# Image seeds without empty matmuls, merged statistics matmuls, pair-interleaved sums and a reordered prologue in a normalise-and-convolve kernel

## The diff under test

- The matmuls on zeros inside the units are gone. Eight of them on `ps_y` and two on `ps_x`, now 128 rows deep, run once in the prologue; `seed` waits for the joining operation that read its banks last.
- The sums and the sums of squares lie in one tile, `moments`. One step per unit, at stream 4, adds up the squares of unit u+2 and the sums of unit u+3, by two matmuls on 64 columns each. Before there were two steps, at streams 1 and 6.
- `eo` and `part` are laid out as [N, 2], and the joining operations and seeds walk the columns outermost and the two PSUM banks innermost.
- On ScalarE and VectorE the operations of a unit are ordered anew.
- In the prologue the points and the weights are loaded from GpSimd's queue, the filter's scaling is VectorE's, a small identity serves the first transposition, the first mean comes before the last third of the filter matmuls, and `sums(1)`, `squares(1)` and `sums(2)` move, so that the first convolution now stands behind the statistics matmuls of units 1 and 2.
- The last unit's eight stores are issued by SyncE and ScalarE, four each.

```diff
-        xsum = sb("xsum", [128, PER], fp32)
-        ssq = sb("ssq", [128, PER], fp32)
+
+        moments = sb("moments", [128, 2 * PER], fp32)
+        ssq = moments[:, 0:PER]
+        xsum = moments[:, PER:2 * PER]
...
-        eo = sb("eo", [128, 2, N], fp32)
-        part = sb("part", [128, 2, 2, N], fp32)
+        eo = sb("eo", [128, N, 2], fp32)
+        part = sb("part", [128, 2, N, 2], fp32)
...
-        zeros = sb("zeros", [1, 128 + N], fp16)
+        zeros = sb("zeros", [128, 512], fp16)
...
-        mean_ps = ps_stat[:, 0:PER]
-        var_ps = ps_stat[:, PER:2 * PER]
+        var_ps = ps_stat[:, 0:PER]
+        mean_ps = ps_stat[:, PER:2 * PER]
...
+        def mean_fold(u):
+            return (1, 3)[u] if isinstance(u, int) and u < 2 else u + 2
+
+        def var_fold(u):
+            return 2 if isinstance(u, int) and u == 0 else u + 3
+
+        def put(queue, u, par, m, g):
+            queue.dma_start(dram_rows(out, u, m, g),
+                            result[32 * g:32 * g + 32, par, PLANE * m:PLANE * (m + 1)].rearrange(
+                                "c (n w) -> c n w", w=SIDE)).then_inc(stored[par], DMA)
+
+        def last_store(queue, first):
+
+            queue.wait_ge(combined, OUTS * UNITS)
+            for m in range(PER):
+                for g in (first, first + 2):
+                    put(queue, UNITS - 1, (UNITS - 1) % 2, m, g)
...
         def pair_of(t):
-            return t[:, :, 0:N]
+            return t[:, :, 0:N].rearrange("p k n -> p n k")
 
 
         def two_phases(flat, k):
-            return flat.rearrange("p (n k) -> p k n", k=4)[:, k::2, :]
+            return flat.rearrange("p (n k) -> p n k", k=4)[:, :, k::2]
...
+            last_store(sp, 0)
...
+            def seed(u, r, k, first=False):
+
+                if first:
+                    act.wait_ge(marked, k + 1)
+                else:
+                    act.wait_ge(combined, OUTS * (u - 1) + (3, 5)[k])
                 photo = xraw[:, PER * r:PER * (r + 1), :].rearrange("p m n -> p (m n)")
-                act.activation(pair_of((ps_x, ps_y)[k]).rearrange("p k n -> p n k"),
-                               two_phases(photo, k).rearrange("p k n -> p n k"),
+                act.activation(pair_of((ps_x, ps_y)[k]), two_phases(photo, k),
                                ACT.Copy, scale=scales[:, 2:3]).then_inc(seeded, 1)
...
             def step(u, h, nth, nxt, stats, early, first=False, second=False):
                 a = 1 - h % 2
                 if nxt:
                     high(u + 1, a, *BATCHES[0], first=first)
-                    high(u + 1, a, *BATCHES[1], first=first)
-                middle(u, first)
-                seed(u, h, 0)
                 if stats:
                     squares(u + 2, (h + 2) % RING)
                 if nxt:
+                    high(u + 1, a, *BATCHES[1], first=first)
+                middle(u, first)
+                seed(u, h, 0, first)
+                if early:
+                    sums(u + 3, (h + 3) % RING, nth)
+                if nxt:
                     for batch in BATCHES[2:]:
                         high(u + 1, a, *batch, first=first)
-                seed(u, h, 1)
-                if early:
-                    sums(u + 3, (h + 3) % RING, nth)
+                seed(u, h, 1, first)
                 if stats:
                     root(u + 2)
                     normalise(u + 2, (h + 2) % RING)
...
-            sums(1, 1, 0)
             act.wait_ge(xn_zeroed, 4)
             normalise(0, 0, first=True)
-            act.wait_ge(scales_ready, 1)
-            for t, pair in enumerate((ps_eo, ps_x)):
-                act.wait_ge(kern_in_psum, 2 * t + 2)
-                act.activation(kern[:, :, :, t, :].rearrange("p j q (r o) -> p r (j q) o", r=2),
-                               pair[:, :, 0:256].rearrange("p r (v o) -> p r v o", o=CH),
-                               ACT.Copy, scale=scales[:, 0:1]).then_inc(kern_ready, 1)
+
+            def filter_high(n):
+                act.wait_ge(filt_summed, (3, 1, 0, 2, 0)[n])
+                act.wait_ge(kern_ready, 2)
+                src, dst = filters(n)
+                act.activation(flat(w[:, 0, dst]), flat(src), ACT.Copy).then_inc(whi_ready, 1)
+
             act.wait_ge(edges_zeroed, 2)
             high(0, 0, *BATCHES[0], first=True)
-            high(0, 0, *BATCHES[1], first=True)
-            squares(1, 1)
-
-            def filter_high(n):
-                act.wait_ge(filt_summed, (3, 1, 0, 2, 0)[n])
-                src, dst = filters(n)
-                act.activation(flat(w[:, 0, dst]), flat(src), ACT.Copy).then_inc(whi_ready, 1)
-
             filter_high(0)
             filter_high(1)
-            high(0, 0, *BATCHES[2], first=True)
-            high(0, 0, *BATCHES[3], first=True)
+            high(0, 0, *BATCHES[1], first=True)
+            sums(1, 1, 0)
             filter_high(2)
             filter_high(3)
             filter_high(4)
-            high(0, 0, *BATCHES[4], first=True)
-            high(0, 0, *BATCHES[5], first=True)
+            for batch in BATCHES[2:]:
+                high(0, 0, *batch, first=True)
+            squares(1, 1)
+            sums(2, 2, 0)
             root(1)
-            sums(2, 2, 0)
             normalise(1, 1, first=True)
             act.wait_ge(bias_loaded, DMA)
...
+            last_store(act, 1)
...
             def twice(ap):
-                return ap.unsqueeze(1).broadcast_to([128, 2, N])
+                return ap.unsqueeze(2).broadcast_to([128, N, 2])
...
-            def step(u, h, nth, nxt, stats):
+            def step(u, h, nth, nxt, stats, early):
                 a = 1 - h
                 if nxt:
                     odd_differences(u + 1, a)
                     differences(u + 1, a)
-                if stats:
-                    mean(u + 2)
-                if nxt:
+                    low(u + 1, a, *BATCHES[0])
+                    low(u + 1, a, *BATCHES[1])
                     second_differences(u + 1, 0)
                     second_differences(u + 1, 2)
-                    low(u + 1, a, *BATCHES[0])
                 outs_0(u)
                 if nxt:
-                    low(u + 1, a, *BATCHES[1])
+                    low(u + 1, a, *BATCHES[2])
                 outs_1(u)
+                if stats:
+                    spread(u + 2)
                 if nxt:
-                    low(u + 1, a, *BATCHES[2])
                     low(u + 1, a, *BATCHES[3])
-                outs_2(u, h, nth)
+                if stats:
+                    rstd(u + 2)
+                if early:
+                    mean(u + 3)
                 if nxt:
                     low(u + 1, a, *BATCHES[4])
-                if stats:
-                    rstd(u + 2)
+                outs_2(u, h, nth)
                 if nxt:
                     low(u + 1, a, *BATCHES[5])
                 outs_3(u)
                 outs_4(u, h)
 
+            dve.memset(zeros[:, :], 0.0).then_inc(zeros_built, 1)
...
+            mean(0)
...
-            mean(0)
             dve.wait_ge(scales_in_psum, 1)
-            dve.tensor_copy(scales[:, :], ps_y[:, 1, 0:3]).then_inc(scales_ready, 1)
+            dve.tensor_copy(scales[:, :], ps_s[:, 128:131]).then_inc(scales_ready, 1)
+            dve.wait_ge(scales_ready, 1)
+            spread(0)
             rstd(0, first=True)
-            mean(1)
-            dve.wait_ge(scales_ready, 1)
-            odd_differences(0, 0)
-            differences(0, 0)
+            for t, pair in enumerate((ps_eo, ps_x)):
+                dve.wait_ge(kern_in_psum, 2 * t + 2)
+                dve.tensor_scalar(kern[:, :, :, t, :].rearrange("p j q (r o) -> p r (j q) o", r=2),
+                                  pair[:, :, 0:256].rearrange("p r (v o) -> p r v o", o=CH),
+                                  scales[:, 0:1], None, ALU.mult).then_inc(kern_ready, 1)
...
+            odd_differences(0, 0)
+            differences(0, 0)
             low(0, 0, *BATCHES[0])
+            filter_low(0)
             low(0, 0, *BATCHES[1])
-            filter_low(0)
+            filter_low(1)
             second_differences(0, 0)
             second_differences(0, 2)
-            filter_low(1)
-            low(0, 0, *BATCHES[2])
-            low(0, 0, *BATCHES[3])
-            filter_low(2)
-            filter_low(3)
-            filter_low(4)
-            low(0, 0, *BATCHES[4])
-            low(0, 0, *BATCHES[5])
+            mean(1)
+            for batch in BATCHES[2:4]:
+                low(0, 0, *batch)
+            for n in (2, 3, 4):
+                filter_low(n)
+            for batch in BATCHES[4:]:
+                low(0, 0, *batch)
+            spread(1)
             rstd(1)
+            mean(2)
...
+            for t in range(2):
+                pool.dma_start(pts[:, t, :], P[t:t + 1].rearrange("t c (a k) -> (t c a) k", a=CHUNKS)
+                               ).then_inc(points_loaded, DMA)
```

(168 more changed lines are left out.)

## What the kernel has to compute

```python
# x: (32, 32, 56, 56) f32, weight: (32, 32, 9), P: (2, 32, 9), bias: (32,)
def construct_kernel(weight, P):      # nine points per channel, spread bilinearly over 7x7 taps
    ph = clip(P[0], -3, 3) + 3;  pw = clip(P[1], -3, 3) + 3
    ih, iw = floor(ph), floor(pw);  rh, rw = ph - ih, pw - iw
    kern = zeros((32, 32, 7, 7))
    for di, dj, frac in [(0,0,(1-rh)*(1-rw)), (0,1,(1-rh)*rw), (1,0,rh*(1-rw)), (1,1,rh*rw)]:
        kern = kern.at[:, cidx, ih + di, iw + dj].add(weight * frac[None], mode='drop')
    return kern

def _gn(v):                           # 32 groups of one channel: mean and variance of each plane
    return (v - mean(v, (H, W))) / sqrt(var(v, (H, W)) + 1e-5)

out = x + conv2d(_gn(x), construct_kernel(weight, P), padding=3) + bias
```

## Where the time went without the edit

| | |
|---|---|
| time, median of 3 | 374.69 us |
| the profiled execution | 374.54 us, span 372.7 us |
| TensorE (PE) busy | 330.5 us, 89% of the span, 3426 matmuls |
| VectorE (DVE) busy | 301.7 us, 81% |
| ScalarE (ACT) busy | 245.4 us, 66% |
| the chain that ended last | PE 60%, DVE 12%, issue 10%, ACT 1% |
| mean granted TensorE clock | 0.954 of full speed |

### Its profile

How to read it: one execution, slowest core, us unless ns; L and a number is a source line. 1 busy time by engine, 2 the same in 40 slices (tenths; PEclk the granted TensorE clock), 3 DMA queues, 4 the chain that set the end, 5 groups by cost and what they waited for, 6 DMA issues and landing times.

```text
span 372.7 us, 9633 instructions
## 1 busy us (share of the span) xinstructions
PE 330.5 (89%) x3426; PEld 206.7 (55%) x3426; DVE 301.7 (81%) x418; ACT 245.4 (66%) x361; POOL 99.1 (27%) x222
## 2 busy tenths in 40 slices
PE   2811799999999999999999999999999999999990
PEld 2600455666656665666655665666556665656560
DVE  6139599989898988989898989899898989898331
ACT  2297786868586785958585858678695858380110
POOL 6002405041424232240504142423224050415000
PEclk9965599999999999999999999999999999999996
DMA  8832608989899989899998989997999976676704
GB/s 144 147 60 57 181 2 183 182 199 204 187 198 194 204 165 216 152 215 173 204 194 189 200 175 197 179 217 150 210 165 215 161 185 138 158 168 164 163 1 86
DMA packets 128424, 61.30 MB, mean 164 GB/s; under 512 B 122228, under 2 KB 122260, under 8 KB 128404
## 3 DMA queue, kind: packets, MB, share of 16 engines
q1 hardware_dynamic: 117108, 25.34, 42.3%
q0 software_dynamic: 9216, 35.30, 41.6%
q10 hardware_dynamic: 2080, 0.40, 0.6%
HBM read 12.88 MB, written 12.85 MB: 69 GB/s over the span
## 4 chain that ended last, share of the span: by engine, by line
PE 60%; DVE 12%; issue 10%; ACT 1%; DVEq 0%
PE ps_s L713 19%; PE ps_x L713 18%; PE ps_eo L713 17%; DVE part L451 4%; DVE xs L447 3%; PE ps_y L696 2%; PE ps_x L696 2%; PE ps_y L713 2%; DVE result L451 2%; PE ps_stat L665 1%; ACT std L297 1%; DVE rtmp L420 1%; DVE rinv L414 1%; DVE scale L425 1%; DVE rtmp L418 1%
## 5 line engine op out<-in xcount | busy, mean ns | idle before, releaser
L642 POOL DMA_DIRECT2D xb<-xs x192 | 92.9, 491 | 244.0 <-ACT xs L322 129.7
L713 PE MATMUL ps_s<-xs,w 128*64 128x392 f16 (+1 forms) x576 | 108.6, 339 | 7.2 <-DVE part L451 5.9
L713 PE MATMUL ps_s<-xb,w 128*64 128x392 f16 (+1 forms) x576 | 108.4, 339 | 6.3 <-DMA xb<-xs 6.3
L713 PEld LDWEIGHTS ps_s<-xs,w 128*64 128x64 f16 x576 | 61.9, 111 | 37.7 <-issue 10.4
L309 ACT ACTIVATE xn<-xraw,offset,scale 96x784 f32<-96x784 f32 x64 | 67.2, 1049 | 19.6 <-DVE offset L427 18.3
L713 PE MATMUL ps_x<-xs,w 128*64 128x392 f16 x384 | 71.2, 342 | 0.0
L713 PE MATMUL ps_x<-xb,w 128*64 128x392 f16 x384 | 71.2, 342 | 0.0
L713 PE MATMUL ps_eo<-xb,w 128*64 128x392 f16 (+1 forms) x384 | 70.7, 342 | 0.0
L713 PE MATMUL ps_eo<-xs,w 128*64 128x392 f16 (+1 forms) x384 | 70.7, 342 | 0.0
L713 PEld LDWEIGHTS ps_s<-xb,w 128*64 128x64 f16 x576 | 61.7, 111 | 8.6 <-DMA xb<-xs 6.7
L713 PEld LDWEIGHTS ps_eo<-xs,w 128*64 128x64 f16 x384 | 41.7, 112 | 27.2 <-issue 6.5
(11 more groups left out here) (87 smaller groups left out, 437.6 us busy)
## 6 DMA issues: line engine op xcount, KB each, us to landing
xb<-xs POOLq DMA_DIRECT2D x96, 180.0 KB, 4.3
xb<-xs POOLq DMA_DIRECT2D x96, 179.0 KB, 4.8
out<-result SPq DMA_DIRECT2D x128, 98.0 KB, 3.4
xraw<-x SPq DMA_DIRECT2D x124, 98.0 KB, 5.8
xraw<-x ACTq DMA_DIRECT2D x4, 98.0 KB, 3.6
wnat<-L_conv_weight SPq DMA_DIRECT2D x1, 36.0 KB, 1.9
pts<-L_conv_P ACTq DMA_DIRECT2D x2, 1.1 KB, 1.9
biascol<-L_conv_bias SPq DMA_DIRECT2D x1, 0.5 KB
```

What stands on the lines that cost most here:

```text
L642: pool.dma_start(dst[32 * g:32 * g + 32, 0:run - QP * past], src[32 * f:32 * f + 32, QP * past:run]).then_inc(shifted[par][b], DMA)
L713: last = pe.matmul(into[p:p + HALF, :, :, 0:wide], w[:, n // 2, s, q, t, :], xs_or_xb[:, par, s, n % 2, :, t:t + ROWS, q:q + wide], start= ...
```

## Forecast, written ahead of the run

TensorE was taken to bound the steady units, VectorE close behind; 22 us from fourteen units, about 1 us from each of the last two and 2 us from the last stores sum to 26 us: 349 us predicted, 341 to 358.

## Timing with the edit

Faster: a run takes 8.2% less time than it did.

After the change the kernel takes 344.94 us, the median of four runs (342.3 to 347.63), against 374.66 us before. The slowest of the four lies over 1.5% above the fastest and counts as slow, so that the ratio, 0.918 with an interval of 0.911 to 0.926, is that of the other three. The four runs of the kernel after lie further apart than those of before (374.5 to 374.84), and the profiled execution shown here is the slowest of them: 347.63 us, with a span of 345.8 us.

The account below looks back on a forecast made before the run.

Parts of the forecast that it names:

- the empty matmuls lie on its path: TensorE's units: one pair on zeros, with the mean's matmul, costs 0.74 us, the second pair 0.43 us, all on the path.
- both statistics steps: TensorE's units: both steps lie on the path, the other one estimated at 0.3 us; the change removes one of the two.
- The saving of 1.6 us a unit: Steady units: about 1.2 us from zeros and one statistics step, plus the wait ahead of stream 0.
- The wait ahead of stream 0: TensorE waits for the joining operation, estimated at 0.4 us a unit; should go as VectorE gets lighter.
- VectorE's load: VectorE busy 301.7 us, 18.9 us per unit; after the change some 17.8 us, letting TensorE run at about 18.5 us.
- result writes at every second element: VectorE's two result-writing operations: from 1.66 us at every fourth element to about 1.05 us, 1.2 us less per unit.
- The strongest way to the slower side: Alternate PSUM banks slow five joining operations to 1.7 us; VectorE over 20.5 us a unit, near 382 us; slower 0.05.
- the lighter VectorE would let TensorE run: Steady units: VectorE, needing some 17.8 us, lets TensorE run at about 18.5 us a unit.
- 22 us were forecast: Steady units: fourteen units at 1.6 us each give 22 us.
- the last two units: Last two units, without statistics: about 1 us saved in each.
- the prologue nothing: Prologue: the earlier mean helps, but the first convolution waits for more statistics, so nothing was counted.
- the last stores: End of kernel: stores take 5.29 us to issue from one queue; from two, 2 us taken off.

## Looking back

### Why the prediction was right

The main cause of the 29.7 us between the medians: before the change a unit lasted 20.1 us, bounded by TensorE's own stream with VectorE close behind it, and the change took 1.83 us of work out of every unit of that stream and let VectorE keep up. With nothing but the pair layout in the old kernel (the two banks' columns side by side, so that results are written at every second element), TensorE alone was on the chain, at 19.55 us a unit; the changed kernel's undisturbed unit is 17.72 us. The difference is 0.86 us of empty matmuls, 0.55 us of statistics (two steps of 0.31 us became one of 0.07 us), and about 0.42 us by which the streams themselves became shorter. Of that, 0.34 us lies in the streams that had followed a 128-column matmul (4.25 to 4.13 us, 4.38 to 4.29 us, 2.12 to 1.99 us), and 0.06 us in stream 0, the first of the unit's nine, which had followed none. Marking the banks once, alone in the old kernel, gave 13.9 us; four empty matmuls a unit put back into the new one cost 8.5 us.

VectorE's side is less well shown. With the banks marked in the old kernel its path set the unit, at 19.2 us; in the changed kernel with the old layout it set 18.2 us, without the waits for ScalarE. That 1.0 us must come from the merged statistics or the new orders, neither of which was run alone; the prediction gave the orders no price. How much of the gain each of them is worth is not shown.

Point by point:

- That TensorE bounds the unit and that the empty matmuls lie on its path held, at 0.43 us a pair. The prediction had both statistics steps on the path as well. By the profile of before only the first was, with 0.31 us; the second stood behind stream 5, where the chain ran through VectorE. With the pair layout alone in the old kernel, both were on TensorE's chain, at 0.31 us each, against 0.3 estimated for the second.
- The saving of 1.6 us a unit was too small: an undisturbed unit fell by 2.42 us, from 20.14 to 17.72. The statistics step that stays was left at its old price, and split into two matmuls on 64 columns it leaves 0.07 us of the chain; the shorter streams were counted as nothing. The Trainium skill, "TensorEngine Tiling (Array Packing)", Key Properties, says that changing the tiling mode drains TensorE. The traces are in line with it, with 0.31 us for a step on 128 columns among 64-column streams, 0.07 us for one on 64, and a shorter stream behind it (1.99 us in place of 2.12); no run here tells such a drain from the price of the wider matmul itself.
- The wait ahead of stream 0 was put at 0.4 us and laid to VectorE's load. With the pair layout alone in the old kernel it went, and the mean unit fell from 20.14 to 19.59 us: 7.9 us of time.
- That result writes at every second element cost no more than contiguous ones held: 1.03 us against 1.66. The Trainium skill, "SBUF — State Buffer", Door 1, says that at least two accesses must fall into a 16-byte line for full speed; the trace agrees, with one f32 in 16 bytes at 1.66 us and two at 1.03. The same passage allows a stride of four f32 for free, which the trace does not bear out.
- The strongest way to the slower side, that reading PSUM banks by turns would slow the joining operations to 1.7 us, did not come: the three that read two banks by turns took 1.03 to 1.04 us.
- VectorE's load was taken too high. The prediction divided its whole busy time by 16 and got 18.9 us a unit; that counts the prologue's work as well, and over eight steady units before it was 144.93 us, 18.1 us each. From 18.9 us it forecast 17.8 us after the change (18.9 less its 1.2 is 17.7); over 13 units it was 16.6 us.
- The step that failed is that the lighter VectorE would let TensorE run, with nothing else in the way. The new order puts the sums ahead of the second seed, where they overtake the image loads; the statistics matmuls wait for them, and in the profiled run this made the mean unit 18.4 us in place of 17.7.
- So the agreement in the units is luck: 22 us were forecast and 22.3 us measured in the profiled execution, because a saving that was 0.8 us a unit too small met a wait of 0.7 us a unit that was not foreseen. With half of the later image loads left out, the same 13 units were some 29.5 us shorter than before the change.
- Hence the pairs gave nothing as things stand: with the layout put back the changed kernel took 344.4 us, because VectorE then sets 18.2 us. With half of the later loads left out it took 337.9 us with the pairs and 344.8 us without. The pairs' gain of 6.9 us is there, and the waits for the loads take it back.
- Outside the steady units the prediction was near: the last two units gave 3.1 us against 2, the prologue nothing, as forecast. What follows the last unit's start gave 1.4 us against 2 for the last stores; 0.6 us of it is the shorter last joining operation, and from the first store's issue to the end it is 6.8 us in place of 7.5. All of it is 26.9 us in the profiled execution, against 26 forecast.

Still open: whether the loads are late by the 6.8 us that their eight issues take or by the DMA engines' load, and what makes the changed kernel's runs differ by 5 us. With half of the later loads left out four of five runs lie within 0.2 us of each other, which points to the loads, but no run shows it.

### What to carry to other kernels

Price what stands between the matmuls of a long stream from the chain of waits, and count also the stream behind it, which was longer here behind a matmul of another width; with both, 1.83 us went out of each unit. When a forecast comes out, check its terms too: here two errors of 0.7 and 0.8 us a unit cancelled. When one engine is made lighter, ask which buffer it now wants sooner: work moved ahead of its old place can overtake a load that had never been waited for, and the gain shows only once that wait is gone. Take an engine's work per unit from a steady stretch, not from its total, which holds the prologue as well.

### What the runs showed of the hardware

- Two f32 statistics matmuls of 64 columns each, between streams of 64-column pairs, leave 0.06 to 0.07 us of the chain when nothing holds them up; one step of 128 columns left 0.31 us, and the stream behind it took 2.12 us in place of 1.99. Two matmuls on zeros with 128 columns leave 0.43 us, although only one row of weights is used.
- PSUM banks marked once by matmuls on zeros took ScalarE's seeds and the streams added to them for 16 units: the old kernel with that alone is 13.9 us faster.
- VectorE writes 784 f32 at every second element as fast as side by side (1.03 us), and at every fourth in 1.66 to 1.70 us; it reads two PSUM banks by turns in 1.03 to 1.04 us, against 1.03 us one bank after the other.
